# A transformer program on one Trainium2 core: the last unit's two products joined, two down products moved, low parts formed on GpSimd

**Trace summary.** The page is one execution under the profiler, slowest core; times in us unless marked ns, Lnnn a source line. Parts: engine busy times, 40 slices in busy tenths (PEclk is TensorE's granted clock), DMA queues, the critical chain, the costliest instruction groups (busy, mean ns, idle before and its releaser), DMA issues. The chain is left out here.

```text
span 4220.8 us, 70160 instructions
## 1 busy us (share of the span) xinstructions
PE 3889.4 (92%) x27516; PEld 2084.3 (49%) x27516; DVE 2706.7 (64%) x4529; ACT 2085.8 (49%) x5411; POOL 1286.4 (30%) x1056
## 2 busy tenths in 40 slices
PE   7978879797999999999999999999999999997988
PEld 3543344343555555555555555555555555553543
DVE  2444457635777777777777877777777876774432
ACT  2322222124566566655666666665566666662232
POOL 0002000003523553345533552355533652330000
PEclk9989999898999999999999999999999999998899
DMA  2000000002100210011100210011100210010000
GB/s 64 1 23 1 13 20 1 20 1 83 36 14 19 59 34 19 19 42 41 36 19 14 59 39 14 19 49 45 27 16 19 59 34 19 14 39 13 1 24 20
DMA packets 70827, 114.54 MB, mean 27 GB/s; under 512 B 21676, under 2 KB 41321, under 8 KB 70249
## 3 DMA queue, kind: packets, MB, share of 16 engines
q1 hardware_dynamic: 70504, 110.11, 9.5%
HBM read 61.85 MB, written 4.19 MB: 16 GB/s over the span
## 5 line engine op out<-in xcount | busy, mean ns | idle before, releaser
L1933 POOL TENSOR_TENSOR l2f_by_token<-l2f_by_token,l2f_sin_part 128x512 f32<-128x512 f32 x384 | 509.4, 1329 | 1649.7 <-DVE l2f_sin_part L1755 1649.7
L41 PE MATMUL l2f_ps<-l2f_wqkv,l2f_xs 128*128 128x512 f32 x1152 | 680.3, 591 | 36.9 <-DVE l2f_sin_part L1755 31.4
L2011 ACT ACTIVATE l2f_by_token<-l2f_ps,l2f_neg_max 128x128 f32<-128x128 f32 x1536 | 548.8, 417 | 61.3 <-DVE l2f_neg_max L1763 61.3
L1939 POOL TENSOR_TENSOR l2f_by_token<-l2f_by_token,l2f_rnorm 128x512 f32<-128x512 f32 x384 | 399.2, 1071 | 176.8 <-ACT l2f_rnorm L1989 176.8
L42 PE MATMUL l2f_ps<-l2f_wqkv_low,l2f_xs 128*128 128x512 bf16 x1152 | 452.2, 393 | 0.0
L43 PE MATMUL l2f_ps<-l2f_wqkv,l2f_xs_low 128*128 128x512 bf16 x1152 | 449.8, 390 | 0.0
L1751 DVE TENSOR_TENSOR l2f_by_token<-l2f_ps,l2f_rotary 128x512 f32<-128x512 f32 x384 | 263.2, 685 | 207.7 <-ACT l2f_qk_squares L1978 203.6
L1978 ACT ACTIVATE l2f_qk_squares<-l2f_ps 128x512 f32<-128x512 f32 x384 | 224.3, 591 | 338.4 <-PE l2f_ps L43 338.4
L2011 ACT ACTIVATION_READ_ACCUMULATOR l2f_by_token<-l2f_ps,l2f_neg_max 128x1 f32 x1536 | 380.5, 256 | 0.0
L1613 PE MATMUL l2f_ps<-l2f_qT,l2f_wo 128*128 128x512 f32 x768 | 378.4, 615 | 0.0
L41 PE MATMUL l2f_ps<-l2f_xn_high,l2f_w 128*128 128x512 f32 (+1 forms) x576 | 321.1, 557 | 32.6 <-DVE l2f_lows L1837 29.5
(11 more groups left out here) (454 smaller groups left out, 7481.8 us busy)
## 6 DMA issues: line engine op xcount, KB each, us to landing
l2f_v_by_window<-l2f_v_by_window SPq DMA_DIRECT2D x168, 256.0 KB, 3.1
l2f_by_token<-in_L_ffn_Wqkv SPq DMA_DIRECT2D x72, 256.0 KB, 2.9
l2f_by_token<-in_L_ffn_W SPq DMA_DIRECT2D x36, 256.0 KB, 3.0
l2f_wo<-in_L_ffn_Wo SPq DMA_DIRECT2D x6, 1024.0 KB, 5.7
l2f_rotary<-in_rotary SPq DMA_DIRECT2D x6, 512.0 KB, 3.7
x<-in_xT SPq DMA_DIRECT2D x2, 1024.0 KB, 6.5
l0f_w<-in_L_ffn_W SPq DMA_DIRECT2D x2, 1024.0 KB, 5.6
l1f_weights<-in_L_ffn_w SPq DMA_DIRECT2D x2, 1024.0 KB, 6.4
```

The lines of the kernel that those rows point to most:

```text
L41: pe.matmul(out, weights[0].bitcast(F32R), moving[0].bitcast(F32R), start=start, stop=False)
L1933: pool.tensor_tensor(part, part, tsn[:, n % 2, :], ALU.add).then_inc(rope_ready.sem, 1)
L1939: pool.tensor_tensor(view, view, r, ALU.mult).then_inc(tok_ready.sem, 1)
L2011: ins = act.activation(prob[:, p % 2, (a2 * NT + t) * P:(a2 * NT + t + 1) * P], ps[:, h % 4, t * P:(t + 1) * P], ACT.Exp, bias=negmax[:, h ...
```

**Timings so far.**

| | before |
|---|---|
| median of 3 runs | 4222.41 us (4207.19 to 4238.32) |
| profiled execution's own time | 4222.58 us |
| its span in the trace | 4220.8 us |
| TensorE (PE) busy | 3889.4 us, 92% |
| VectorE (DVE) busy | 2706.7 us, 64% |
| ScalarE (ACT) busy | 2085.8 us, 49% |
| GpSimd (POOL) busy | 1286.4 us, 30% |

**Reference program.**

```python
for layer in range(6):
    x = x + attn_layer(shift_tokens(x), Wqkv, qs, ksc, Wo)      # l2norm, rotary, local softmax
    x = x + ffn_layer(shift_tokens(x), g, bln, W1, b1, W2, b2)

def ffn_layer(x, g, bln, W1, b1, W2, b2):
    mu = x.mean(-1, keepdims=True)
    var = ((x - mu) ** 2).mean(-1, keepdims=True)
    xn = (x - mu) / jnp.sqrt(var + 1e-05) * g + bln             # the inner norm
    hg = xn @ W1 + b1
    a, gate = jnp.split(hg, 2, -1)                              # value, gate: 682 each
    return a * jax.nn.gelu(gate, approximate=False) @ W2 + b2
```

**Change tried.** The hidden columns are cut as 4 x 128 + 106 + 64. W1's last 64 value columns and last 64 gate columns lie side by side, and unit 5 is one product of 128 columns, with the value in partitions 0 to 63 and the gate in 64 to 127 of one bank. Down product 4 moves behind the first scores, down product 5 into the attention, behind the scores of heads 2 and 3, and the update of x (`finish`) goes behind the normalisation of head 1. ScalarE writes the normed x a second time, in full, and GpSimd subtracts the high part from it. The load of W1 comes in more blocks, that of b1 in more transfers.

```diff
-    FR = F - (NF - 1) * P
+    FR = P // 2
+    ROWS = [P] * (NF - 2) + [F - FR - (NF - 2) * P, FR]
+    FIRST = [sum(ROWS[:f]) for f in range(NF)]
...
+        w1_parts = [(0, 0, BANK), (BANK, BANK, F - BANK), (F, 2 * F - FR, FR), (F + FR, F, BANK), (F + FR + BANK, F + BANK, F - FR - BANK)]
...
-                       (3, 5): [("down", 3), ("up", 5), ("down", 4)]}
+                       (3, 5): [("down", 3), ("up", 5)]}
...
-            return order + last[0:2] + ["scores"] + ([("down", 5)] if ffn else []) + last[2:4]
+            return order + last[0:2] + ["scores"] + ([("down", 4)] if ffn else []) + last[2:4]
...
                     if i + 1 < NP:
                         scores(it, i + 1)
+                    if i == 0 and before is not None:
+                        down(before, NF - 1)
                     if i >= 1:
                         turn_prob(i - 1)
...
             def up(it, f):
...
-                for half in (1, 0):
+                if f < NF - 1:
+                    parts = [(ROWS[f], 0, F + FR + FIRST[f]), (ROWS[f], 1, FIRST[f])]
+                else:
+
+                    parts = [(2 * FR, 0, F - FR)]
+                for rows, bank, first in parts:
...
+            def finish(it):
+
+                dve.wait_ge(z_ready.sem, z_ready.at(it, 1))
+                for m in range(KD):
+                    xm = x_of(m, it, 1)
+                    ins = dve.scalar_tensor_tensor(out=xm, in0=ps[:, 4 + m, :], scalar=b2[:, m:m + 1], in1=xm,
+                                                   op0=ALU.add, op1=ALU.add)
+                ins.then_inc(x_done.sem, 1)
...
                     normalise(it, h)
                     if h + 2 < H:
                         maximum(it, h + 2)
+                    if h == 1 and it:
+                        finish(it - 1)
...
-                    elif name == "xn_low":
-                        k = at[0]
-                        dve.wait_ge(xn_high.sem, xn_high.at(it, k + 1))
-                        dve.scalar_tensor_tensor(out=xn_low[:, k, :], in0=ln.xc[:, k, :], scalar=gb[:, 1, k:k + 1], in1=xn[:, k, :],
-                                                 op0=ALU.add, op1=ALU.subtract).then_inc(xn_split.sem, 1)
...
+            def split_normed(it):
+                for k in range(KD):
+                    pool.wait_ge(xn_full.sem, xn_full.at(it, k + 1))
+                    pool.tensor_tensor(xn_low[:, k, :], ln.xc[:, k, :], xn[:, k, :], ALU.subtract).then_inc(xn_split.sem, 1)
+
+            def rest(it, nxt):
                 for t in range(NT):
                     for u in range(4):
                         n = 4 * t + u
+                        if n == 6 and it is not None:
+                            split_normed(it)
...
+                        act.wait_ge(xn_high.sem, xn_high.at(it, k + 1))
+                        act.activation(ln.xc[:, k, :], ln.xc[:, k, :], ACT.Identity, bias=gb[:, 1, k:k + 1])\
+                            .then_inc(xn_full.sem, 1)
```

More of the change, by code:

```diff
@@ L1364, in local_transformer @@
         cleared = s.sig("cleared")
-        wo_loaded, ffn_loaded = s.sig("wo_loaded", 16), s.sig("ffn_vectors_loaded", 16 * 3)
+        wo_loaded, ffn_loaded = s.sig("wo_loaded", 16), s.sig("ffn_vectors_loaded", 16 * 7)
         tab_loaded, tab_ready = s.sig("tables_loaded", 16 * 3), s.sig("tables_ready")
@@ L1371, in local_transformer @@
                       for n in UNITS for k in range(KD)]
[L1372 to L1375, removed]
+        w1_parts = [(0, 0, BANK), (BANK, BANK, F - BANK), (F, 2 * F - FR, FR), (F + FR, F, BANK), (F + FR + BANK, F + BANK, F - FR - BANK)]
+        w1_source = {to: source for to, source, _ in w1_parts}
+        ffn_blocks = [("L2_ffn_W1", w1, w1_low, P, slice(k, k + 1), slice(to, to + width))
+                      for k in range(KD) for to, _, width in w1_parts]
+        ffn_blocks += [("L2_ffn_W2", w2, w2_low, P, slice(f, f + 2), slice(0, D)) for f in range(0, NF - 2, 2)]
+        ffn_blocks += [("L2_ffn_W2", w2, w2_low, ROWS[f], slice(f, f + 1), slice(0, D)) for f in (NF - 2, NF - 1)]
         qkv_split = s.sig("wqkv_split", 2 * len(qkv_blocks))
@@ L1393, in local_transformer @@
         scaled, xn_high, xn_split = s.sig("xn_scaled", KD), s.sig("xn_high_ready", KD), s.sig("xn_split", KD)
+        xn_full = s.sig("xn_full_ready", KD)
         hidden, g_high = s.sig("hidden_ready", NF), s.sig("hidden_high_ready", NF)
@@ L1447, in load_block @@
                     sp.wait_ge(split.sem, split.at(l, 2 * (n - SLOTS) + 2))
-                source = a[name][bass.ds(l, 1), chunks.start * P:(chunks.stop - 1) * P + rows, columns]
+                first = FIRST[NF - 1] if chunks.start == NF - 1 else chunks.start * P
+                if name == "L2_ffn_W1":
+                    columns = slice(w1_source[columns.start], w1_source[columns.start] + columns.stop - columns.start)
+                source = a[name][bass.ds(l, 1), first:first + (chunks.stop - 1 - chunks.start) * P + rows, columns]
                 width = (chunks.stop - chunks.start) * (columns.stop - columns.start)
@@ L1483, in _ @@
                     .then_inc(ffn_loaded.sem, 16)
-                sp.dma_start(b1[:, :, :], a["b1_columns"][one, :, :].rearrange("l p (g k) -> p (l g) k", g=2))\
-                    .then_inc(ffn_loaded.sem, 16)
+                b1_in = a["b1_columns"][one, :, :].rearrange("l p (g k) -> p (l g) k", g=2)
+                sp.dma_start(b1[:, :, 0:NF - 1], b1_in[:, :, 0:NF - 1]).then_inc(ffn_loaded.sem, 16)
+                spill = P - ROWS[NF - 2]
+                for half in range(2):
+                    to = half * FR
+                    sp.dma_start(b1[to:to + spill, half, NF - 1:NF], b1_in[P - spill:P, half, NF - 2:NF - 1], allow_slow_non_contiguous=True)\
+                        .then_inc(ffn_loaded.sem, 16)
+                    sp.dma_start(b1[to + spill:to + FR, half, NF - 1:NF], b1_in[0:FR - spill, half, NF - 1:NF], allow_slow_non_contiguous=True)\
+                        .then_inc(ffn_loaded.sem, 16)
                 sp.dma_start(b2[:, :], a["b2_columns"][one, :, :].rearrange("l p k -> p (l k)"))\
@@ L1575, in scores, with attention @@
                 ins.then_inc(s_ready.sem, 1)
-            def attention(it):
+            def attention(it, before):
                 def turn_prob(p):
@@ L1639, in up @@
             def up(it, f):
-                rows = P if f < NF - 1 else FR
                 if f == 0:
@@ L1646, in up @@
                     pe.wait_ge(hidden.sem, hidden.at(it, f))
-                for half in (1, 0):
+                if f < NF - 1:
[3 more added lines that the diff above has]
+                for rows, bank, first in parts:
                     for k in range(KD):
-                        columns = slice(half * F + f * P, half * F + f * P + rows)
-                        ins = split_matmul(pe, ps[0:rows, 1 - half, :], (w1[:, k, columns], w1_low[:, k, columns]),
+                        columns = slice(first, first + rows)
+                        ins = split_matmul(pe, ps[0:rows, bank, :], (w1[:, k, columns], w1_low[:, k, columns]),
                                            (xn[:, k, :], xn_low[:, k, :]), start=k == 0, stop=k == KD - 1)
@@ L1654, in down @@
             def down(it, f):
-                rows = P if f < NF - 1 else FR
+                rows = ROWS[f]
                 pe.wait_ge(g_ready.sem, g_ready.at(it, f + 1))
@@ L1697, in _ @@
             for it in range(PASSES - 1):
-                attention(it)
+                attention(it, it - 1 if it else None)
                 rest(it, it + 1)
-            attention(PASSES - 1)
+            attention(PASSES - 1, PASSES - 2)
             rest(PASSES - 1, None)
@@ L1843, in rest @@
                         f = at[0]
-                        rows = P if f < NF - 1 else FR
+                        rows = ROWS[f]
                         dve.wait_ge(up_ready.sem, up_ready.at(it, f + 1))
                         dve.wait_ge(gate_ready.sem, gate_ready.at(it, f + 1))
-                        dve.scalar_tensor_tensor(out=gate[0:rows, :], in0=ps[0:rows, 1, :], scalar=b1[0:rows, 0, f:f + 1],
+                        dve.scalar_tensor_tensor(out=gate[0:rows, :], in0=ps[0:rows, 1 if f < NF - 1 else 0, :], scalar=b1[0:rows, 0, f:f + 1],
                                                  in1=gate[0:rows, :], op0=ALU.add, op1=ALU.mult).then_inc(hidden.sem, 1)
@@ L1854, in rest @@
                     elif name == "down" and at[0] == NF - 1:
[L1855 to L1860, removed]
+                        finish(it)
             def leave(first, last):
@@ L1926, in _ @@
         def _(pool):
-            def rest(nxt):
+            def split_normed(it):
[3 more added lines that the diff above has]
+            def rest(it, nxt):
                 for t in range(NT):
@@ L1956, in first_four @@
                 for b in range(B - 1):
-                    rest(l * B + b + 1)
-            rest(0)
+                    rest(l * B + b, l * B + b + 1)
+            rest(None, 0)
```

(10 more changed lines are left out.)

**Estimate beforehand.** TensorE was taken as almost always busy, so its work or waits count in 23 overlapping passes: 2.0 us lost minus 1.4 gained, 0.6 us a pass, 14 us in all, gave 4236 us, range 4185 to 4285.

**After the run.** Run time went up by 1.4%.

The changed kernel takes 4276.68 us (median of 4 runs, 4269.4 to 4279.69) where the kernel before, with a fourth run, took 4217.4 us: ratio 1.0141, 95% interval 1.0122 to 1.0161, so 59 us slower. The forecast was no change beyond 1%, with 14 us slower (0.3%) as the likeliest.

The account below looks back on a forecast made before the run.

Parts of the forecast that it names:

- The sum: Each local-attention pass: 2.0 us lost to later low parts minus 1.4 gained, 0.6 us lost, times 23, 14 us: 4236 us.
- Where GpSimd would be held up: Ahead of the first up product: low parts stand behind two rotary adds (2.95 us), end about 1953.4, 2.0 us later.
- ScalarE's two copies: Inner norm's low parts: ScalarE's two copies were claimed to fit its gaps; no size given.
- VectorE's freed time: Inner norm's low parts: VectorE gets 2.7 us back, but TensorE does not wait for VectorE just after.
- The gain at the end: End of each pass: 2.3 us of TensorE work go, of which 0.8 to 2.3 us gained, likely 1.4.
- The wait for the update of x: End of a pass: first probability transposes wait for this 1.41 us VectorE update, now later, behind the attention's second normalisation.
- the slower way: Per pass: 106-column unit at 42-column pace (0.84 us), subtractions 2.6 us late, gain 0.8; 2.6 us lost, 4283 us.

**Why the prediction was wrong.**

The main cause of the slower kernel is TensorE's clock. At two groups of waits, the one for GpSimd's low parts ahead of unit 0 and the one for GpSimd's scaled rows at the end of a pass, the granted clock falls to half: 28 stretches, 105.8 us at half clock, none before. With products that no one reads in these waits, and everything else as in the changed kernel, the stretches are gone and the time falls from 4277 to 4214 us, that of the kernel before (4218 us). At half clock half of the work is lost, 53 us of 105.8. In the profiled executions the 23 passes from the first unit 0 to the last took 2689.3 us before, 2743.5 us with the change and 2693.9 us with the unread products, so 49.6 us came back there. The Trainium skill, "TensorE: Matmul & The Clock Gate", section "HAM oscillation — how this bites in real kernels", counts such time in the same way, as throttled time times one half; the traces here agree within 4 us. The rest of the 62 us is not shown to be these passes' clock: what lies ahead of them and behind them took 1509 to 1538 us in the seven profiled executions.

Single passes show it too. From the first product of unit 0 to the next it is 116.9 us in the kernel before:

```profile
1128.54 0.50 PE L41 MATMUL l2f_ps<-l2f_xn_high,l2f_w 128*128 128x512 f32 x1 [1.09 <-DVE l2f_lows L1837]
...
1245.43 0.49 PE L41 MATMUL l2f_ps<-l2f_xn_high,l2f_w 128*128 128x512 f32 x1 [1.08 <-DVE l2f_lows L1837]
```

In the changed kernel:

```profile
1124.62 0.49 PE L41 MATMUL l2f_ps<-l2f_xn_high,l2f_w 128*128 128x512 f32 x1 [2.15 <-POOL l2f_lows L1952]
...
1243.49 0.50 PE L41 MATMUL l2f_ps<-l2f_xn_high,l2f_w 128*128 128x512 f32 x1 [2.14 <-POOL l2f_lows L1952]
...
1360.73 0.50 PE L41 MATMUL l2f_ps<-l2f_xn_high,l2f_w 128*128 128x512 f32 x1 [2.14 <-POOL l2f_lows L1952]
```

The first of these passes has one half-clock stretch and takes 118.9 us; the second has none and takes 117.2 us. So without the clock the change costs 0.35 us a pass, 8 us in 23 passes.

Against the projection's product ahead of it, unit 0 starts 1.45 us later. In the kernel before it is 3.17 us from that product to unit 0 (at 1951.46), in the changed kernel 4.62 us (2079.39 to 2084.01):

```profile
1948.29 0.49 PE L41 MATMUL l2f_ps<-l2f_wqkv,l2f_xs 128*128 128x512 f32 x1 [1.04 <-DVE l2f_sin_part L1755]
...
1949.78 0.60 PE L1549 MATMUL l2f_ps<-ident,l2f_by_token 128*128 128x128 f32 x4
```

Point by point:

- **The sum took a wait of TensorE at its length.** This is the step that failed. It set 2.0 us a pass for the later low parts against 1.4 us gained at the end, 14 us in all, and had no term for the clock. Both terms were somewhat large, and their difference, 14 us, is near the 8 us of the passes that kept their clock; the clock took some 50 us more. The low parts alone on GpSimd, in the kernel before, made it 63 us slower: unit 0 starts 1.45 us later, 33 us in 23 passes, and 61.4 us at half clock in that run's trace are 31 us of work.
- **Where GpSimd would be held up was right, the size not.** The new work does stand behind the two rotary adds. But unit 0 started 1.45 us later, where 2.0 were forecast. The rotary adds got shorter, 2.51 us for two where 2.95 us were counted. With the low parts on GpSimd they took 2.5 us, in the changed kernel and with this part of the change alone; with the low parts back on VectorE they took 2.96 us. The Trainium skill, "GPSIMD Engine Reference", section "Key points", says that GpSimd shares its SBUF interfaces with VectorE; these times are in line with it, and no run here isolates it.
- **ScalarE's two copies did not all fit its gaps.** The transposes ahead of unit 0 start 1.86 us behind the projection's product, 1.49 us before, and wait 0.22 us for ScalarE. Here that is hidden behind the low parts, and it is why TensorE's wait for these grew by less than unit 0 was late: from 1.08 to 2.14 us in the pass shown and from 29.5 to 55.8 us in all, 1.1 us a pass.
- **VectorE's freed time brought TensorE nothing of its own**, as forecast: TensorE's wait for VectorE's rotary parts was 31.4 us before and 30.8 us after.
- **The gain at the end was right.** Forecast were 0.8 to 2.3 us a pass, likely 1.4. With the low parts back on VectorE, and so the joined product and the moves alone, the kernel took 4195 us, ratio 0.9937: 23 us less than before by the medians, 27 us by the ratio, 1.0 to 1.2 us for each of the 23 passes; a pass of its trace takes 115.8 us where it took 116.9. The wait for the update of x came as told, 17.8 us, and the scores' wait for the exponentials fell by 29.4 us. Not seen was that the transposes would then wait for GpSimd, 37 us where it was 4 us: part of the time of the products that went is TensorE's wait there.
- **The measured time lies near the 4283 us of the slower way by luck.** That way counted a slow unit of 106 columns, subtractions that end 2.6 us late and a gain of 0.8 us. A unit of 106 columns runs at no slower pace than one of 128: its four products went from 2119.61 to 2122.19, 2.58 us, and the four of unit 0 before took 2.67 us (1951.46 to 1954.13). Unit 0 was 1.45 us late, and the gain was 1.1 us.
- **The whole may be slower than its parts.** The ratios of the two parts, 1.0151 and 0.9937, multiply to 1.0087; both together gave 1.0141, and the intervals, 0.3 to 0.5% on each part, leave that open. By the traces the 23 passes took 62.8 us more and 19.3 us less with the parts, 54.3 us more with both, 11 us over the sum. The end of the pass lost its clock 11 times with both, 3 times with the joined product alone and 7 times with both and unit 0's wait filled, though the waits there are as long (36.7, 37.4 and 36.9 us). Why it falls more often is open.

With the late low parts left in place but their clock kept, the kernel took 4214 us, 19 us more than with the low parts on VectorE, 25 us by the ratios; passes without a half-clock stretch differ by 1.45 us, 33 us in 23. So the change lost 50 to 62 us to the clock, and the late start of unit 0 used up what the joined product gained.

**What to carry to other kernels.**

Where TensorE is the bound, price a longer wait by what it does to the clock too: with the low parts alone on GpSimd a wait that grew by 1.1 us a pass made the pass 2.7 us longer. Look at waits that stand close together, not at the longest alone: 1.04 and 1.08 us were harmless before, 1.04, 0.22 and 2.14 us were not, and at the end of a pass 1.06, 0.34 and 0.28 us were not either in 11 of 23 passes. No run here gives a limit, in length or in sum. Look at the granted clock in windows of a few microseconds around each wait, in the kernel as it is and after the work has moved off a busy engine; where a wait can't be shortened, products that no one reads can keep the clock, and they tell its cost from that of the wait.

**What the runs showed of the hardware.**

The fall comes at the wait, and not always at its end. In the pass shown the products have already begun: at 2084.35 the first bfloat16 product still runs at full speed (0.39 us), and from 2085.18 to 2087.79 those with low parts take 0.64 to 0.65 us. In 6 of the 17 cases the clock's record has it fall up to 0.5 us before the first product, which is then slow from its start, 0.80 us where it was 0.49:

```profile
1720.15 0.80 PE L41 MATMUL l2f_ps<-l2f_xn_high,l2f_w 128*128 128x512 f32 x1 [2.13 <-POOL l2f_lows L1952]
```

It does not come in every pass: 17 of 23 at unit 0 in the changed kernel, with the same wait each time (2.13 to 2.15 us). And with 1.67 us of unread products in that wait, and 0.64 us of it left open, the clock kept 1.00 in all 23.
